# Opening a macro's node sums one cycle later in a graph-network kernel

**Trace summary.** The page is one execution under the profiler, slowest core; times in us unless marked ns, Lnnn a source line. Parts: engine busy times, 40 slices in busy tenths (PEclk is TensorE's granted clock), DMA queues, the critical chain, the costliest instruction groups (busy, mean ns, idle before and its releaser), DMA issues. The chain is left out here.

```text
span 1409.1 us, 63622 instructions
## 1 busy us (share of the span) xinstructions
PE 1238.7 (88%) x26084; PEld 1175.0 (83%) x26084; DVE 1255.6 (89%) x3954; ACT 644.2 (46%) x1430; POOL 1071.0 (76%) x702
## 2 busy tenths in 40 slices
PE   4566899998989889899989989999999989999767
PEld 3455798898989889898989989898898989889765
DVE  7887798998989889898989889998998989999877
ACT  6324444454545444454544545454444545444205
POOL 3978887887878787777868787887878778787634
PEclk9789999999999999999999999999999999999989
DMA  5779797897979897888979788897978989896641
GB/s 154 281 176 236 151 187 161 184 196 151 209 152 201 165 189 160 179 188 165 201 155 203 159 180 193 170 212 160 198 160 191 180 160 206 171 203 127 154 138 63
DMA packets 243296, 249.00 MB, mean 177 GB/s; under 512 B 151960, under 2 KB 192665, under 8 KB 241849
## 3 DMA queue, kind: packets, MB, share of 16 engines
q1 hardware_dynamic: 128824, 145.51, 39.2%
q0 software_dynamic: 88256, 27.10, 23.7%
q10 hardware_dynamic: 25920, 72.29, 18.3%
HBM read 140.75 MB, written 31.76 MB: 122 GB/s over the span
## 5 line engine op out<-in xcount | busy, mean ns | idle before, releaser
L727 POOL DMA_INDIRECT sums<-vv,sidx x606 | 983.2, 1622 | 276.0 <-issue 167.0
L1702 PE MATMUL rank_ps<-area,loop 128*128 128x65 bf16 x17640 | 660.7, 196 | 49.6 <-DVE loop L1258 40.0
L1702 PEld LDWEIGHTS rank_ps<-area,loop 128*128 128x128 bf16 x17640 | 632.7, 100 | 59.6 <-DVE loop L1258 48.0
L1258 DVE TENSOR_SCALAR loop<-iota,local 128x512 bf16<-128x512 int16 (+1 forms) x1440 | 447.9, 379 | 4.2
L1687 PE MATMUL rank_ps<-r_d,oh 128*128 128x196 bf16 x2880 | 374.0, 255 | 46.3 <-issue 21.5
L1687 PEld LDWEIGHTS rank_ps<-r_d,oh 128*128 128x128 bf16 x2880 | 233.9, 99 | 80.1 <-issue 25.8
L1240 DVE TENSOR_SCALAR oh<-iota,rank 128x384 bf16<-128x384 int16 x960 | 257.2, 338 | 0.0
L970 ACT ACTIVATE loop<-rank_ps 128x392 bf16<-128x392 f32 x360 | 174.0, 497 | 67.7 <-PE rank_ps L1687 59.6
L970 ACT ACTIVATE staged<-rank_ps 128x392 bf16<-128x392 f32 x360 | 177.6, 496 | 40.1 <-PE rank_ps L1687 30.6
L959 ACT ACTIVATE vv<-c_ps 128x396 f32<-128x396 f32 x101 | 50.5, 500 | 318.0 <-PE c_ps L1676 271.0
L948 ACT ACTIVATE r_d<-z_ps 128x512 f32<-128x512 f32 x258 | 153.8, 596 | 92.0 <-PE z_ps L1657 53.6
(11 more groups left out here) (210 smaller groups left out, 949.4 us busy)
## 6 DMA issues: line engine op xcount, KB each, us to landing
ids_s<-ids SPq DMA_DIRECT2D x202, 192.0 KB
area<-loop ACTq DMA_DIRECT2D x240, 147.0 KB
et_d<-in_e_t SPq DMA_DIRECT2D x120, 256.0 KB
ids_d<-ids SPq DMA_DIRECT2D x120, 256.0 KB
area<-staged ACTq DMA_DIRECT2D x180, 147.0 KB
et_s<-in_e_t SPq DMA_DIRECT2D x101, 192.0 KB
sums<-vv,sidx POOLq DMA_INDIRECT x606
sums<-dense POOLq DMA_DIRECT2D x4, 1625.0 KB
```

Source lines behind the costliest of these rows:

```text
L727: nc.gpsimd.indirect_dma_start(out=sums[t][:, :], out_offset=bass.IndirectOffsetOnAxis(ap=index, axis=0), in_=rows, in_offset=None, comput ...
L1258: nc.vector.tensor_scalar(oh2[h][:, g, 0:units * P], iota[:, 0:units * P], local[:, n.mod(2), at:at + 1], None, ALU.is_equal).then_inc(nod ...
L1702: ins = nc.tensor.matmul(l2_ps[h][:, u * W:u * W + w], oh2[h][:, g % MACRO, u * P:(u + 1) * P], rows[:, PARTS[r]:PARTS[r] + w], start=g % ...
```

**Starting point.**

| What | Before |
|---|---|
| Time, median of 3 runs | 1417.38 us (1412.45 to 1421.77) |
| The profiled execution, its span | 1410.96 us, 1409.1 us |
| VectorE (DVE) busy | 1255.6 us, 89% |
| TensorE (PE) busy | 1238.7 us, 88% |
| GpSimd (POOL) busy | 1071.0 us, 76% |
| ScalarE (ACT) busy | 644.2 us, 46% |
| A node mask (L1258), mean of 1440 | 379 ns |
| An addition to the totals (L1266), mean of 240 | 424 ns |
| Copies from `staged` and `loop` to `area` (L984) | 147.0 KB each issue |

**Computes.**

```
h   = relu(layernorm(x))
msg = relu(concat([h[dst], edge_attr]) @ W1a + b1a) @ W1b + b1b
agg = segment_sum(msg, src) / max(count(src), 1)
out = x + relu(concat([h, agg]) @ W2a + b2a) @ W2b + b2b
```

**Patch.** The sums begin 7 cycles behind the routing instead of 6, so that there are 7 cycles after the last routed group. The special order of the opening cycle is removed on VectorE and TensorE. The local numbers and the first half of the masks of each sums cycle, a macro's first too, are made late in the cycle before, behind the slot masks. On ScalarE the first copies of a macro, from the third macro on, wait until TensorE has ended the sums of the macro whose half of `routed` they overwrite.

```diff
-FIRST = (1,) * MACRO
-LAST = tuple(int(k < SPARSE - DENSE) for k in range(MACRO))
+BEHIND = MACRO + 1
+FIRST = (1,) * BEHIND
+LAST = tuple(int(k < SPARSE - DENSE) for k in range(BEHIND))
...
-        cycle(s, n, Count(t), t < DENSE, t >= MACRO)
+        cycle(s, n, Count(t), t < DENSE, t >= BEHIND)
...
                     def skew(t):
                         act.wait_ge(routed_ready, done(t.times(len(FILLS), len(FILLS))))
+                        if t.base % MACRO == 0 and t.base >= 2 * MACRO:
+                            act.wait_ge(summing, done(BUCKETS * (t.base - MACRO)))
...
-                        now = t.plus(-MACRO)
-                        opens = now.base % MACRO == 0
-                        if sums_too and not opens:
+                        now = t.plus(-BEHIND)
+                        if sums_too:
                             nodes(now, 1)
...
-                        if sums_too and opens:
-                            locals_of(now)
-                            nodes(now, 0)
                         if routes and following(DN, t) and on_vector(DN, t.plus(1)):
                             split_dense(t.plus(1))
-                        if sums_too and opens:
-                            nodes(now, 1)
...
-                        if sums_too and now.base % MACRO < MACRO - 1:
+                        if -1 <= now.base < DENSE - 1:
                             locals_of(now.plus(1))
                             nodes(now.plus(1), 0)
...
                 def cycle(s, n, t, routes, sums_too):
-                    now = t.plus(-MACRO)
+                    now = t.plus(-BEHIND)
...
-                        opens = sums_too and now.base % MACRO == 0
-                        early = ((), (), (), (0,), (1,), (2, 3, 4, 5)) if opens else ((0,), (1,), (2,), (3,), (4,), (5,))
                         for f in range(len(FILLS)):
...
                             route(t, f)
-                            sums_of(*early[f])
+                            sums_of(f)
```

More of the change, by code:

```diff
@@ L60 @@
 SHIFT = 1.5 * 2.0 ** 23
-FIRST = (1,) * MACRO
-LAST = tuple(int(k < SPARSE - DENSE) for k in range(MACRO))
+BEHIND = MACRO + 1
+FIRST = (1,) * BEHIND
+LAST = tuple(int(k < SPARSE - DENSE) for k in range(BEHIND))
 EVEN = SPARSE - sum(FIRST) - sum(LAST)
-BODY = tuple((t + 1) * EVEN // (DENSE - MACRO) - t * EVEN // (DENSE - MACRO) for t in range(DENSE - MACRO))
+BODY = tuple((t + 1) * EVEN // (DENSE - BEHIND) - t * EVEN // (DENSE - BEHIND) for t in range(DENSE - BEHIND))
 CHOSEN = 7
@@ L1495, in cycle @@
                         if sums_too:
-                            dve.wait_ge(summing, done(t.times(BUCKETS, BUCKETS - MACRO * BUCKETS)))
+                            dve.wait_ge(summing, done(t.times(BUCKETS, BUCKETS - BEHIND * BUCKETS)))
                             dve.sem_inc(summed, PER)
```

**Outcome.** The kernel now needs 3.3% less time.

The changed kernel took 1371.39 us (1367.75 to 1372.96), the kernel before in the same rounds 1418.62. The ratio is 0.9669, with a 95% interval of 0.963 to 0.9707: faster by 3.3%, or 47 us. The profiled execution's span fell from 1409.1 to 1369.9 us.

What follows compares the result with a forecast made beforehand. VectorE and TensorE were both taken as nearly full (89% and 88%), so only a gap both feel could be won. 1417 - 38 + 2 + 10, less a few us of VectorE's waits, gave about 1388 us, range 1368 to 1408.

Steps and rivals of the forecast that it cites:

- The main cause: At macro openings VectorE waits 69.8 us in all for the last copies, TensorE then 40.0 us for masks; VectorE's wait should vanish.
- What an opening costs: Opening cycle of each macro, 11.90 us against 9.94 for ordinary cycles: about 2.0 us more, 38 us over nineteen openings.
- TensorE's load: At openings, TensorE idles little more than VectorE, so gains of up to 3.5 us each (66 us) were ruled out.
- The hold: ScalarE's first copies wait, evictions start late, TensorE's second routing step may wait 0.5 us per macro: 10 us, at most 1.5 each.
- The extra cycle of sums: After the routing, added masks and additions cost 5.4 us, but the tail opening's wait, about as long, goes; 2 us counted.
- VectorE's wait for TensorE's sums: VectorE's waits on TensorE were to shrink as well, taking a few us off the forecast time.
- The way to the other side: Late copies hold ScalarE 2.5 us per opening and TensorE loses all: 48 us against 38, 1429 us; slower by over 1%: 0.05.

**Why the prediction was right, and which terms were off.**

The prediction was 1388 us, between 1368 and 1408, faster; the kernel took 1371.39 us instead of 1418.62. Direction and range held, but the gain of 47 us is half as large again as the 30 that were forecast, and the time lies only 3 us inside the lower end of the range. In what follows an opening is the cycle in which, before the change, the sums of a macro began, and the hold is the wait that the change puts before ScalarE's first copies of a macro.

- **The main cause was named rightly.** VectorE waited 69.8 us in 20 openings for the last copies of a macro, and TensorE, with no masks, waited with it (40.0 us); after the change 1.9 us and 6.4 us of these waits are left. That VectorE's wait is the cause, and not the order of the work in the opening, is shown by the kernel before with the last copies of 18 macros sent to a buffer that nobody reads. Order, lag, copies and bytes stayed, only what those 18 openings wait for was changed, and it took 1362.5 us against 1417.42, or 55 us less.
- **What an opening costs was mis-sized, at 2.0 us.** The prediction set an opening of 11.90 us against the mean of five ordinary cycles, 9.94. But the openings of the kernel before were just those 19 cycles that have no sparse group to work on. Such a cycle takes about 9 us when nothing holds it: with the wait taken out, the openings took 8.99 us on the mean, against 12.04 before. So the cost was 3.05 us, or 55 us in 18 openings. That this is just what the run gained is in part chance: the two profiled executions differ by 47.4 us, as the other cycles of that run were about 0.1 us longer each. The trace of before alone could have told: the opening's timeline on VectorE has no row of the sparse work.
- **TensorE's load allowed more than the prediction thought.** The prediction counted 2.0 us for an opening and not the 3.5 or so of VectorE's wait, because TensorE idles little more than VectorE. The opening became 3.33 us shorter on the mean (12.04 to 8.71), and the cycle behind it 0.86 longer (9.93 to 10.79). A part of TensorE's busy time of before was the same work at a lower clock: it fell from 1238.7 to 1218.4 us, while the mean granted clock rose from 0.950 to 0.968.
- **The hold was priced about right, at 0.5 us per macro and 10 us in all.** With the first copies not held, the changed kernel took 1359.28 us; by the ratios the hold costs about 8 us, a rough figure, as the intervals overlap. Its way is as predicted in the place that was read: an eviction comes late, and a routing step of TensorE waits for it, the third and not the second, by 0.55 us. The measured terms, 1418.6 - 55 + 8 and half a microsecond at the tail, give 1372 us, the measured time.
- **The extra cycle of sums cost less than the 2 us that were set for it.** From the last slot masks to the end the kernel took 95.2 us before and 95.7 after. The wait for the copies that stood there before, 3.55 us and not the 5 or so that were set, did not go altogether: it was 1.94 afterwards. What else made up for the added masks is not shown.
- **VectorE's wait for TensorE's sums was to shrink by a few us.** It rose, from 31.0 to 39.1 us. This term failed, and it was small. With the first copies not held it was 24.9 us, so the rise goes with the hold; that is one trace of each kernel.
- **The way to the other side exists, but the new order of VectorE avoids it.** The prediction had the held copies cost 2.5 us at each opening if TensorE lost all of their delay. With the lag of seven, the hold, and the old order of the opening a loss of that size came about, on VectorE: it waited 64.7 us for ScalarE's eviction of the sparse sums, which stood behind the held copies, and the kernel took 1405.38 us. With the hold taken away from that kernel as well it took 1370.41. By the ratios the hold costs 2.3 us per macro in the old order and about 0.5 in the new one. The traces give the likely reason: in the new order VectorE makes half of the masks of the cycle ahead of its first need of ScalarE. The lag with its hold alone would have brought 0.8%; with the new order they brought 3.3%.

Whether the new order is worth anything by itself, without the hold, stays open: with the lag and no hold, the old order took 1370.41 us and the new one 1359.28, on different runs of the kernel before, and the intervals of their ratios (0.961 to 0.9678 and 0.9567 to 0.9662) overlap.

**What to carry to other kernels.**

Price a stall by a cycle that does the same work without the stall, not by the mean of the cycles around it: here the stalled cycles had less to do than the others, and this hid a third of the stall. When a wait is moved to another engine's queue, look at what stands behind it in that queue and who needs that next; the same 2.5 us of held copies cost 2.3 us per macro or about 0.5, and by the traces it mattered whether the waiting engine had other work to do at that point. To price a wait without a race, send the data that it waits for to a buffer that nobody reads; the sums then lack those rows, and only the time counts.

**What the runs showed of the hardware.**

TensorE's clock takes a part in such a stall. In the opening before the change that was read, TensorE was busy for 1.84 of 4 us, and the 3 us that followed ran at a granted clock of 0.50, at which four routing matmuls took 0.85 us instead of 0.51. With the wait taken out the same stretch ran at 1.00. The Trainium skill ("TensorE: Matmul & The Clock Gate", Part 1 on the HAM clock gate) says that the gate has just two rates, full and half; the trace agrees with its 0.50. In 15 of the 18 openings from cycle 12 on the mean clock of the cycle was 0.73 to 0.87 before the change; at the same places it was 0.81 to 0.85 in 4 after, and 1.00 in the others. TensorE's busy time over the whole kernel fell from 1238.7 to 1218.4 us for the same matmuls. Busy time times mean clock stayed (1238.7 x 0.950 = 1177, 1218.4 x 0.968 = 1179), so here the lower clock accounts for the difference, and the busy share of before overstated the load.

How much of the stall is the clock's was not tested by itself. In the opening that was read it lies within the 0.48 us by which the wait for the first sums got shorter. Two other openings of the kernel before show more. The windows are the whole cycles (after the window its length, then busy time and instructions of PE, PEld, DVE, ACT and POOL, the granted clock, the DMA share and GB/s), and the rows are VectorE's wait for the copies and its first addition behind it, with the idle time ahead in a bracket:

```profile
955.05:965.87 10.82, 7.48 (x146) 6.36 (x143) 7.37 (x26) 4.22 (x10) 8.99 (x7) 1.00 0.64 113
771.22:784.00 12.78, 9.69 (x142) 8.18 (x139) 7.31 (x26) 4.54 (x10) 10.77 (x7) 0.73 0.73 135
```

```profile
961.52 0.18 DVE L1249 SCALAR_TENSOR_TENSOR local<-area 128x12 f32<-128x12 bf16 x1 [3.41 <-DMA area<-staged]
...
965.52 0.43 DVE L1266 TENSOR_TENSOR dense<-rank_ps,dense 128x260 f32<-128x260 f32 x1
```

```profile
777.87 0.18 DVE L1249 SCALAR_TENSOR_TENSOR local<-area 128x12 f32<-128x12 bf16 x1 [3.62 <-DMA area<-staged]
...
783.65 0.43 DVE L1266 TENSOR_TENSOR dense<-rank_ps,dense 128x260 f32<-128x260 f32 x1 [1.82 <-PE rank_ps L1702]
```

VectorE's work and its wait for the copies are nearly the same in both. At full clock the opening took 10.82 us and VectorE did not wait for TensorE's sums; at a mean clock of 0.73 it took 12.78, and VectorE waited 1.82 us for them. So the 3.05 us of an opening are the wait for the copies together with what follows from it, the lower clock included.

ScalarE ran nothing else while it issued copies: in one macro before the change, four copies took 2.44 to 2.99 us and seven 5.58, 0.6 to 0.8 us each, and no activation lies inside these rows.
